# A macaron layer on eight cores: a second buffer for transformed weights, a respaced side schedule, another prologue and another order of the down tiles

### Which function is being tuned?

```python
x = x + 0.5 * ffn(layernorm(x))
x = x + attn(layernorm(x))
x = x + 0.5 * ffn(layernorm(x))

def attn(u):                       # rank 64, 256 states
    state = apply_butterfly(u @ W_b_rank @ W_b_state, A_factors)
    return state @ W_c_rank @ W_c_model + D_vec * u

def ffn(x):                        # 2048 -> 8192 -> 2048, fwht: Walsh-Hadamard transform
    x = fwht(x * SU_ug) / 64
    up   = x @ W_up.T   * (Wscale_ug[:8192] * 64)
    gate = x @ W_gate.T * (Wscale_ug[8192:] * 64)
    x = fwht(silu(gate) * up * SU_dp) / 64
    return x @ W_down.T * (Wscale_dp * 64)
```

### What does the change do?

`WO` becomes two buffers, the second of which lies over `WBR`, `GP` and `MT`; these are loaded and cleared later. The side schedule is respaced, and `Y` (store) and its reload `YL` are separate steps. The prologue uses eight PSUM banks, loads blocks 0 to 3 into separate buffers as far as they fit, and writes the second transform's result straight into the tiles `TP[0]`, without the store to and reload from `traw`. `KJ` goes from (10, 16) to (12, 17). In the items, the results of products 3 and 4 stay in `SIL12` and `SIL21`, and the wait on the store of `GO` comes at position 14. In the down stage, quarters of tiles 6 and 7 of each row of eight are interleaved.

```diff
-KJ = (10, 16)
+KJ = (12, 17)
+UNITS = [(8 * r + q, h) for r in range(14)
+         for q, h in [(q, h) for q in range(6) for h in range(4)]
+         + [(6, 0), (6, 1), (7, 0), (7, 1), (6, 2), (6, 3), (7, 2), (7, 3)]]
...
-    h1 = [[("H1", b, g) for g in range(8)] + [("Y", b)] for b in range(4)]
-    h2 = [[("H2", b, g) for g in range(8)] + [("TST", b)] for b in range(4)]
-    pro += [("L", 0), ("L", 1)] + norm_pro(0) + h1[0] + [("L", 2)] + norm_pro(1) + h2[0] + h1[1] + [("L", 3)]
-    pro += norm_pro(2) + h2[1] + h1[2] + [("TL", 0, 0, 0)] + norm_pro(3) + h2[2] + h1[3]
+    h1 = [[("H1", b, g) for g in range(8)] + [("Y", b), ("YL", b)] for b in range(4)]
+    h2 = [[("H2", b, g) for g in range(8)] for b in range(4)]
+    pro += [("L", 0), ("L", 1), ("L", 2)] + norm_pro(0) + [("L", 3)] + h1[0] + norm_pro(1) + h1[1]
+    pro += norm_pro(2) + h2[0] + h1[2] + norm_pro(3) + h2[1] + h1[3]
     pro += [("WSUM", 0, m, r) for m in range(2) for r in SUMS]
-    pro += h2[3] + [("TL", 0, 0, 1), ("TL", 0, 0, 2), ("TL", 0, 0, 3)]
-    pro += [("TS", 0, 0, o, x) for o in range(1, 6) for x in range(4)]
+    pro += h2[2] + h2[3] + [("TS", 0, 0, o, x) for o in range(1, 6) for x in range(4)]
...
     for b in range(4, 8):
-        s = 1 + 20 * (b - 4)
+        s = 1 + 25 * (b - 4)
...
         for g in range(8):
-            put(s + 14 + g, "H1", b, g)
-            put(s + 28 + g, "H2", b, g)
-        put(s + 21, "Y", b)
-        put(s + 35, "TST", b)
-    assemble(0, 1, 101)
+            put(s + 21 + g, "H1", b, g)
+            put(s + 41 + g, "H2", b, g)
+        put(s + 29, "Y", b)
+        put(s + 34, "YL", b)
+        put(s + 49, "TST", b)
+    assemble(0, 1, 132)
     for a in range(64):
-        s = 104 + 5 * a
-        put(max(s - 9, 101), "W1L", a)
+        s = 6 + 11 * a // 2
+        put(max(s - 9, 1), "W1L", a)
         for x in range(4):
             put(s + x, "TP1", a, x)
-        put(s + 3, "W1S", a)
+        put(s + 4, "W1S", a)
     for m in range(64):
-        s = 434 + 6 * m
-        put(s - 6, "Z2L", m)
+        s = 376 + 7 * m
+        put(s - 9, "Z2L", m)
         for x in range(4):
             put(s + x, "TP2", m, x)
-        put(s + 3, "TP2S", m)
+        put(s + 4, "TP2S", m)
...
         for g in range(8):
-            put(s + 34 + g, "H1", 8 + b, g)
-            put(s + 48 + g, "H2", 8 + b, g)
-        put(s + 41, "Y", 8 + b)
-        put(s + 55, "TST", 8 + b)
+            put(s + 39 + g, "H1", 8 + b, g)
+            put(s + 59 + g, "H2", 8 + b, g)
+        put(s + 47, "Y", 8 + b)
+        put(s + 52, "YL", 8 + b)
+        put(s + 67, "TST", 8 + b)
...
-        WO = AT("WO", 7 * 512, BF16, aX + 8 * KB)
+        WO = [AT("WO0", 7 * 512, BF16, aX + 8 * KB), AT("WO1", 7 * 512, BF16, aK)]
...
-                    if x == 0 and m > 0:
-                        e.wait_ge(wo_st, 16 * m)
+                    if x == 0 and m >= 2:
+                        e.wait_ge(wo_st[m % 2], 16 * (m // 2))
...
+                    if B < 4:
+                        out = TP[0][((2, 3), (4, 5))[g // 4][B // 2]][:, :].rearrange(
+                            "p (j n) -> p j n", j=8)[:, 2 * (g % 4):2 * (g % 4) + 2,
+                                                     256 * (B % 2):256 * (B % 2) + 256]
...
-                    if n > 0:
-                        e.wait_ge(g_st, 16 * n)
-                    e.scalar_tensor_tensor(g_(3), PS[3][:, :], u1, SIL12[:, :], OP.mult, OP.mult
+                    e.scalar_tensor_tensor(SIL12[:, :], PS[3][:, :], u1, SIL12[:, :], OP.mult, OP.mult
...
                     e.wait_ge(v_cu22, n + 1)
+                    if n > 0:
+                        e.wait_ge(g_st, 16 * n)
                     e.scalar_tensor_tensor(g_(5), CB22[:, :], u2, SIL22[:, :], OP.mult, OP.mult
...
             e.dma_start(out=H64[:, :], in_=h64i2).then_inc(kc_ld["h64"], 16)
-            e.dma_start(out=WBR[:, :], in_=wbr).then_inc(kc_ld["wbr"], 16)
+            e.wait_ge(xs_ld["E"], 16)
```

More of the change, by code:

```diff
@@ L146, in _schedule @@
         for q in range(4):
[L147 to L154, removed]
+            put(s + 7 + q, "C", 8 + b, 0, q)
+            put(s + 14 + q, "SUB", 8 + b, 0, q)
+            put(s + 15 + q, "U", 8 + b, q)
+        put(s + 12, "ST", 8 + b, 0, 0)
+        put(s + 12, "ST", 8 + b, 0, 1)
+        put(s + 12, "R", 8 + b, 0)
+        put(s + 13, "RT", 8 + b, 0)
+        put(s + 20, "MI", 8 + b)
         for g in range(8):
-            put(s + 19 + g, "MO", 8 + b, g)
+            put(s + 22 + g, "MO", 8 + b, g)
         for q in range(4):
[L158 to L166, removed]
-        for g in range(8):
-            put(s + 34 + g, "H1", 8 + b, g)
-            put(s + 48 + g, "H2", 8 + b, g)
-        put(s + 41, "Y", 8 + b)
-        put(s + 55, "TST", 8 + b)
-    assemble(1, 1, U0[1] + 2 + 41 * 3 + 57)
+            put(s + 24 + 2 * q, "XADD", 8 + b, q)
+            put(s + 25 + 2 * q, "C", 8 + b, 1, q)
+            put(s + 35 + q, "SUB", 8 + b, 1, q)
+        put(s + 31, "X2S", 8 + b)
+        put(s + 33, "ST", 8 + b, 1, 0)
+        put(s + 33, "ST", 8 + b, 1, 1)
+        put(s + 33, "R", 8 + b, 1)
+        put(s + 34, "RT", 8 + b, 1)
+        put(s + 36, "RF", 8 + b, 1)
+        for g in range(8):
+            put(s + 39 + g, "H1", 8 + b, g)
[3 more added lines that the diff above has]
+        put(s + 67, "TST", 8 + b)
+    assemble(1, 1, U0[1] + 200)
     e = D0[0] + 448
-    put(e - 24, "TL", 1, 0, 0)
-    put(e - 24, "TL", 1, 0, 1)
+    put(e - 20, "TL", 1, 0, 0)
+    put(e - 20, "TL", 1, 0, 1)
     for x in range(4):
@@ L191, in _side_banks, with go @@
 def _side_banks():
-    used = [0, 0]
+    used = [0] * 8
     at = {}
     nxt = 0
-    for step in PRO + [s for t in sorted(SIDE) for s in SIDE[t]]:
+    def go(step, ring):
+        nonlocal nxt
         if step[0] == "ST" and step[3] == 1:
@@ L200, in _side_banks @@
         elif step[0] in ("ST", "H1", "H2", "MI", "MO", "TP1", "TP2", "SUA", "SUB2", "SUC", "SUD", "SUE"):
+            nxt = (nxt + 1) % ring
             used[nxt] += 1
             at[step] = (nxt, used[nxt])
-            nxt = 1 - nxt
-    return at
-SB_AT = _side_banks()
+    for step in PRO:
+        go(step, 8)
+    first = list(used)
+    for t in sorted(SIDE):
+        for step in SIDE[t]:
+            go(step, 2)
+    return at, first
+SB_AT, SB_PRO = _side_banks()
 LN_NO = {}
@@ L314, in KT @@
             return t
+        WBR, GP, MT = KT("WBR", 1024, BF16), KT("GP", 2048, BF16), KT("MT", 256, F32)
         HP, HB = KT("HP", 2048, BF16), KT("HB", 128, BF16)
         H16, H64, ONES = KT("H16", 128, BF16), KT("H64", 128, BF16), KT("ONES", 128, BF16)
-        WBR, GP = KT("WBR", 1024, BF16), KT("GP", 2048, BF16)
         WSCG, WSCU, SUDP = KT("WSCG", 64, F32), KT("WSCU", 64, F32), KT("SUDP", 64, F32)
         WP, WN, DCOL, SUC = (KT(n, 16, F32) for n in ("WP", "WN", "DCOL", "SUC"))
-        MT, VT, RT, RF = (KT(n, 256, F32) for n in ("MT", "VT", "RT", "RF"))
+        VT, RT, RF = (KT(n, 256, F32) for n in ("VT", "RT", "RF"))
         SP_ = KT("SPAD", 256, BF16)
         PS = [stack.enter_context(nc.psum_tensor(f"PS{j}", [128, 512], F32)) for j in range(8)]
-        CONSTS = ("wscg", "wscu", "sudp", "wp", "dcol", "suc")
-        k_ld = {n: SEM("k_" + n) for n in CONSTS}
+        k_ld = SEM("k_ld")
         kc_ld = {n: SEM("kc_" + n) for n in ("hb", "h16", "h64", "wbr")}
@@ L343, in build_nc @@
         v_t = [SEM("v_t0"), SEM("v_t1")]
-        sp, sb = [SEM("side_pe0"), SEM("side_pe1")], [SEM("side_free0"), SEM("side_free1")]
-        xs_ld = {"Q": SEM("xs_ldQ"), "E": SEM("xs_ldE"), "M": SEM("xs_ldM")}
+        sp, sb = [SEM(f"side_pe{b}") for b in range(8)], [SEM(f"side_free{b}") for b in range(8)]
+        xs_ld = {x: SEM("xs_ld" + x) for x in "QEPM"}
         a_c, a_m, a_ln, a_r, v_c1, v_rf, v_sub = (
@@ L361, in build_nc @@
         acc_ld = [SEM(f"acc_ld{d}") for d in range(16)]
-        acc_st = [SEM(f"acc_st{d}") for d in range(16)]
+        acc_st = [SEM(f"acc_st{d}") for d in range(8)]
         block = stack.enter_context(nc.Block())
@@ L375, in sets @@
         def sets(B):
-            if B < 8:
[L378 to L382, removed]
+            if B == 1:
+                return EXS, EXM, ESQ, "E", 1
+            if B == 2:
+                return PXS, QXM[1], QSQ[1], "P", 1
+            if B == 3:
+                return QXS, NXM, NSQ, "Q", 2
+            if B < 8:
+                return QXS, QXM[B % 2], QSQ[B % 2], "Q", max(B - 1, 1)
             b = B - 8
@@ L394, in before, with ts_no @@
             return None
+        def ts_no(B):
+            return (B - 4) // 2 + 1
         def quad(t, q):
@@ L456, in side @@
                     e.wait_ge(v_sub, 4 * LN_NO[(B, 0)] + 4)
+                    if B == 8:
+                        e.wait_ge(kc_ld["wbr"], 16)
                     for c in range(16):
@@ L525, in item @@
                     bank = 3 * m + {5: 0, 2: 1, 1: 2, 3: 0, 4: 1, 6: 0, 7: 1}[r]
+                    if n == 0 and pos <= 6:
```

(176 more changed lines are left out.)

80 lines of the change are left out of this document (40 added, 40 removed).

### What does the profiler show before the change?

One profiled execution on the slowest core, in us unless ns is written; L12 is line 12 of the kernel. 1 busy time (PEld: TensorE's weight loads), 2 busy tenths in 40 slices (PEclk: granted clock), 3 DMA queues, 4 the chain that ended last, 5 costly groups with the idle time before them and its releaser, 6 DMA issues.

```text
span 6154.1 us, 68976 instructions; the slowest of 8 cores (6119.1 to 6154.1 us)
## 1 busy us (share of the span) xinstructions
PE 5194.6 (84%) x23620; PEld 2351.0 (38%) x23620; DVE 2574.0 (42%) x4422; ACT 1091.5 (18%) x1700; POOL 232.7 (4%) x440
## 2 busy tenths in 40 slices
PE   3878888966776667899898887789999999899999
PEld 1433333422332223344344333334444444344444
DVE  3654333443443334421144266665555566411121
ACT  3322332311221111000022023311111111000000
POOL 0000000000000000000000000000000000000000
PEclk6989999988888888999999998999999999999999
DMA  6677778777666776767866855463333356767866
GB/s 184 159 168 159 152 150 154 147 121 127 120 127 124 125 124 122 189 213 250 269 235 236 267 142 134 112 155 84 90 78 83 78 121 128 210 232 251 275 232 226
DMA packets 489062, 1008.09 MB, mean 164 GB/s; under 512 B 23638, under 2 KB 359510, under 8 KB 438486
## 3 DMA queue, kind: packets, MB, share of 16 engines
q1 hardware_dynamic: 427096, 781.00, 42.4%
q0 software_dynamic: 61632, 222.69, 22.4%
HBM read 932.65 MB, written 293.60 MB: 199 GB/s over the span
## 4 chain that ended last, share of the span: by engine, by line
PE 55%; DMA 31%; DVE 7%; issue 4%; ACT 3%; SPq 1%; DVEq 0%; ACTq 0%; POOL 0%; POOLq 0%
PE PS L552 31%; PE PS L577 19%; DMA wdd<-WO 11%; DMA gs<-GO 5%; DMA zdr<-W1O 4%; DMA BP<-gs 3%; DMA WD<-wdd 1%; DVE WS L717 1%; ACT WO L658 1%; PE PS L450 1%; DMA MXS<-x 1%; DMA ydr<-QXMB 1%; PE PS L466 1%; DMA QXS<-x 1%; PE PS L474 1%
## 5 line engine op out<-in xcount | busy, mean ns | idle before, releaser
L552 PE MATMUL PS<-T,WS 128*128 128x512 bf16 x10240 | 2392.6, 389 | 64.7 <-DVE GO L867 50.8
L577 PE MATMUL PS<-BP,WD 128*128 128x512 bf16 x7168 | 1598.8, 383 | 82.1 <-DMA BP<-gs 68.7
L552 PEld LDWEIGHTS PS<-T,WS 128*128 128x128 bf16 x10240 | 1020.2, 100 | 1316.8 <-issue 187.2
L577 PEld LDWEIGHTS PS<-BP,WD 128*128 128x128 bf16 x7168 | 702.4, 99 | 936.7 <-issue 140.1
L552 PE MATMUL PS<-T,WR 128*128 128x512 bf16 x4096 | 976.5, 392 | 2.0 <-DVE VG L855 0.9
L925 DVE SCALAR_TENSOR_TENSOR ACC<-PS,WP,ACC 128x512 f32<-128x512 f32 x320 | 231.2, 747 | 1049.4 <-PE PS L577 1049.4
L552 PEld LDWEIGHTS PS<-T,WR 128*128 128x128 bf16 x4096 | 411.3, 101 | 508.0 <-issue 63.0
L867 DVE SCALAR_TENSOR_TENSOR GO<-PS,WSCU,SIL 128x512 bf16<-128x512 f32 x128 | 96.1, 751 | 982.2 <-DMA gs<-GO 661.6
L474 PE MATMUL PS<-Z,H 128*128 128x512 bf16 x256 | 110.4, 431 | 391.7 <-ACT WO L658 386.7
L717 DVE TENSOR_TENSOR WS<-WX,WR 128x1024 bf16<-128x1024 bf16 x540 | 355.7, 683 | 0.0
L658 ACT CAST WO<-PS 128x512 bf16<-128x512 f32 x256 | 144.0, 590 | 686.9 <-DMA wdd<-WO 594.4
(11 more groups left out here) (160 smaller groups left out, 3046.3 us busy)
## 6 DMA issues: line engine op xcount, KB each, us to landing
WD<-wdd SPq DMA_DIRECT2D x224, 1024.0 KB, 7.2
gs<-GO SPq DMA_DIRECT2D x128, 896.0 KB, 13.8
BP<-gs SPq DMA_DIRECT2D x112, 1024.0 KB, 10.9
WR<-wug POOLq DMA_DIRECT2D x180, 512.0 KB, 9.8
WX<-wug POOLq DMA_DIRECT2D x180, 512.0 KB, 12.4
wdd<-WO SPq DMA_DIRECT2D x64, 896.0 KB, 9.5
W1I<-wdn POOLq DMA_DIRECT2D x64, 512.0 KB, 6.9
zdr<-W1O SPq DMA_DIRECT2D x128, 256.0 KB, 8.0
```

The lines of the kernel that those rows point to most:

```text
L552: ins = e.matmul(PS[bank][:, :], wt[:, j * 128:(j + 1) * 128], TP[p][r][:, j * 512:(j + 1) * 512], start=(j == 0 and not acc), stop=(j == ...
L577: ins = e.matmul(P[:, :], WD[t % 3][:, i * 128:(i + 1) * 128], BP[j % 6][:, (i % 8) * 512:(i % 8 + 1) * 512], start=(i == 0), stop=(i == 31))
```

### How long did it take before?

| | before |
|---|---|
| time, median of 3 runs (lowest, highest) | 6552.43 us (6164.36, 6706.62) |
| the profiled execution's own time | 6155.96 us |
| its span (slowest core), and the eight cores | 6154.1 us, 6119.1 to 6154.1 us |
| mean granted TensorE clock of that core | 0.926 |
| TensorE matmul busy | 5194.6 us (84%), 23,620 instructions |
| VectorE, ScalarE busy | 2574.0 us (42%), 1091.5 us (18%) |
| chain that ended last | PE 55%, DMA 31%, DVE 7%, issue 4%, ACT 3% |
| moved by DMA | 1008.09 MB |

### What happened to the run time?

The kernel now needs 6.2% less time.

| | before | after |
|---|---|---|
| time, median of all executions (lowest, highest) | 6358.9 us (6164.36, 6706.62), 4 | 6035.23 us (5763.64, 6346.95), 4 |
| executions compared | 6164.36, 6165.37 us (and 6155.96, profiled apart) | 5763.64 (profiled), 5797.1 us |
| ratio, after to before | | 0.938, 95% interval 0.926 to 0.949 |
| span of the slowest core | 6154.1 us (core 1) | 5762.1 us (core 7) |
| mean granted TensorE clock of it | 0.926 | 0.949 |

The change made the kernel faster by 6.2%. The span fell by 392 us: 318 us of idle time of TensorE and 74 us of its busy time, at the same 23,620 matmuls.

A forecast was written before the change was run, and what follows sets the result against it. The prediction held the kernel bound, where changed, by TensorE waiting on store-and-reload chains, not matmuls. 340 + 60 + 70 + 35 + 80 + 40 - 45 = 580 us off 6156 us gave about 5580 us, range 5430 to 5900.

The forecast's parts named there:

- the charge of 45 us for new waits: Set against the gains: 45 us for fuller transfers, three more weight visits, and both transforms starting in the first items.
- I expect nearly all of it to go: 340 us: Second transform: two WO buffers and a tile every seven positions take 340 of 386.7 us waited on evictions.
- the case that the transfers pace the transforms: Rival: transfers, not the buffer, pace the transforms; DMA share rises above 0.77, waits return on DMA, kernel about 6200 us.
- The first transform's wait, 60 of 111 us to go: First transform: wider spacing from the new schedule takes 60 of its 111.3 us of waits.
- The norm's reloads, 70 us: Waits on reloaded ydr: splitting YL from Y and moving H2 later saves an estimated 70 us.
- The interleaved down tiles, 35 us: Down stage: interleaved last tiles free the pieces of BP earlier, saving 35 of 68.7 us.
- The clock, 80 us: A stage of some 1,100 us at 0.85 to 0.86 rises to about 0.93, giving back 80 us.
- The prologue, 40 us: Prologue: no raw-transform store and reload (5.50 and 7.13 us), eight banks and earlier loads save 40 us.

### Why was the prediction right in kind and wrong in size?

The forecast was 5580 us, 580 us less than before, in a range of 5430 to 5900 us. The executions compared took 5764 and 5797 us, about 390 us less; the median of all four, 6035 us, lies above the range.

**The main cause.** About half of the gain comes from the second buffer of transformed weights: with the one-buffer wait put back alone, the changed kernel took 5978 to 5999 us. It fell no further because the store of that buffer to DRAM then filled the transfer engines. With nothing changed but where the pieces of this store lie, the kernel took 5452 us, 311 us less, and the share of time in which the transfer engines are busy fell from 0.96 to 0.74 between 1300 and 1700 us, where the second transform runs. (The later loads were not reordered to match, so that version computes with down weights in the wrong order; it moves the same bytes and does the same matmuls.)

**The step that failed** is the charge of 45 us for new waits, set against "I expect nearly all of it to go: 340 us", of the 387 us that TensorE waited on the buffer. The buffer's wait did go entirely, but 213 us came back as a wait for the second transform's input, which had cost 5 us: a net gain of about 179 us. The prediction named the reason, a DMA share of 0.77 and the same bytes in less time, but charged for it, for three more visits of weights and for the transforms' early start only 45 us together, and put the case that the transfers pace the transforms among the unlikely ones. That case came about in half: the share rose to 0.96 to 0.98, and landings of store and load doubled, from 9.5 to 18.7 us and from 11.4 to 20.2 us. What the rows showed and was not read: the engines moved 135 GB/s at a share of 0.77, but 85 GB/s at 0.36 in another stretch, so time per byte differed between the stages. In the kernel before, a packet of 1 KB took 50 ns ahead of the stores of this buffer and 93 ns among them.

**Late issue was a small part at most.** With a third input buffer and loads up to seven positions earlier, the wait on the input vanished, but 174 us stood on the store and on the sums of raw weights (44 us before that edit), and the time fell by no more than about 50 us.

**The first transform's wait, 60 of 111 us to go:** wrong. It was 125 us after, and 137 us with the old pace put back under the rest of the change. It was 146 us too with the slow store moved away. The spacing does not set it. ScalarE, which writes the buffer that this transform waits on, itself stood 177 us for that buffer's own store in the changed kernel, so the same pattern may be at work; that store was not moved or its buffers increased in any run.

**The norm's reloads, 70 us:** about right. Summed over the rows on `ydr`, they went from 121 to 48 us.

**The interleaved down tiles, 35 us:** wrong. The wait on the activation pieces went from 69 us to nothing, but that on the down weights rose from 13 to 76 us, so the two together fell by 6 us. Which part of the reordered issue makes the weights late was not tried.

**The clock, 80 us:** right in size for the whole kernel, 74 us of busy time less for the same matmuls, but in part by luck. In the stretch that the prediction named, TensorE was busy for some 760 us at 0.85 to 0.86; raised to 0.93 these would have given back about 61 us, not 80, and the clock there reached only 0.87 to 0.91. With the store moved, it stood at 1.00 from 1300 to 1700 us, its upper level of 2.4 GHz, while TensorE never rested.

**The prologue, 40 us:** right in size; the first item's sums and matmuls start 39 us earlier. Only 13 us of the 40 came from rows, those of the store and reload that left; how the rest divides between banks and earlier loads was not tried. The prologue and the norm's reloads share part of the same time, so the terms may not simply be added.

**What the sum left out:** 51 us in which the items waited on the first write into `GO`, the buffer of their results. This wait has no row left after the change moved the wait for that buffer's store to the end of the item. It was not tried alone, but it is in both kernels that lack the move and in none that has it. Against it stand 44 us of new waits on weight sums, which the 45 us would have covered by themselves.

### What carries over to other kernels?

Before a buffer is doubled, ask why it is held so long: here one store landed in 9.5 us, and moving its destinations cut the wait in the old kernel from 387 to 153 us without a second buffer (the loads that read it back still have to follow the new order). Read the DMA share together with GB/s, and packet by packet against the same packet size in another stage. Here a share of 0.77 at 135 GB/s was no slack, and doubling the buffer turned 387 us of one wait into 213 us of another. When one wait is removed, look for what is next on the same queue, and let the sum carry that transfer's time rather than a small charge.

### What did the runs show of the hardware?

In these runs the time of a 1 KB write packet depended on where the pieces of its store lie in DRAM. With only a store of the transformed weights under way, its pieces 8 KB apart in seven groups 8 MB apart and written by all eight cores, a packet took 117 ns in the kernel before and 186 ns on the slowest core of the changed one; with the same pieces side by side, in groups of 128 KB, it took 59 ns. The store of the items' results has pieces of the same size 32 KB apart, in groups 4 MB apart, and took 50 to 60 ns a packet ahead of the other stores and 50 to 81 ns among them. So a wide step is not slow in itself; which step or which part of the memory makes the first store slow was not isolated. The Trainium skill, "DMA: Bandwidth & Descriptors", section "Specifications", gives 512 B as the least transfer for line rate: these packets are twice that, and the trace shows that size alone does not settle their cost.

In one execution of the changed kernel cores 2 and 3 ended at 5541 and 5577 us and all others at 5724 to 5762 us; in another, cores 6 and 7 ended at 5603 and 5564 us and their die's other two at 5790 and 5766 us. The Trainium skill, "HBM Reference", section "Specifications (TRN2)", says that the two cores of a memory domain share its bandwidth; that two neighbours were fast together agrees with it, but no run here shows which cores share one.
